# A decoder layer: values and side work split in halves between the pairs of attention products

**Profiler page.** The page is one execution under the profiler, slowest core; times in us unless marked ns, Lnnn a source line. Parts: engine busy times, 40 slices in busy tenths (PEclk is TensorE's granted clock), DMA queues, the critical chain, the costliest instruction groups (busy, mean ns, idle before and its releaser), DMA issues. The chain is left out here.

```text
span 942.5 us, 17671 instructions
## 1 busy us (share of the span) xinstructions
PE 855.8 (91%) x5232; PEld 514.9 (55%) x5232; DVE 656.9 (70%) x1551; ACT 592.9 (63%) x1259; POOL 320.9 (34%) x325
## 2 busy tenths in 40 slices
PE   4599999989999999998999999999984898999987
PEld 2223324435444543543544444336884898999987
DVE  3677678777868778878787787784683565666365
ACT  2236676666677567666666657787761676777654
POOL 1103221220264146226326403316275444455410
PEclk9669999999999999999999999999997999999999
DMA  3734942133135223314513613304423555454892
GB/s 115 166 61 110 201 117 74 40 96 69 44 113 100 50 79 102 96 51 131 79 44 119 132 47 98 123 2 140 135 74 85 146 170 164 137 147 125 230 231 95
DMA packets 103938, 102.15 MB, mean 108 GB/s; under 512 B 26646, under 2 KB 97558, under 8 KB 103574
## 3 DMA queue, kind: packets, MB, share of 16 engines
q1 hardware_dynamic: 91046, 78.93, 32.8%
q0 software_dynamic: 12800, 22.10, 8.4%
HBM read 59.68 MB, written 41.24 MB: 107 GB/s over the span
## 5 line engine op out<-in xcount | busy, mean ns | idle before, releaser
L1421 DVE TENSOR_REDUCE mneg<-bank 128x1 f32<-128x512 f32 x512 | 335.8, 683 | 112.1 <-PE bank L628 110.4
L1133 ACT ACTIVATE probs<-bank 128x512 f32<-128x512 f32 x512 | 284.2, 602 | 193.1 <-PE bank L683 191.6
L628 PE MATMUL bank<-KS,QS 96*128 96x512 bf16 x512 | 201.9, 396 | 25.8 <-DVE mneg L1421 15.2
L683 PE MATMUL bank<-QS,KS 98*128 98x512 bf16 x512 | 195.4, 384 | 2.3 <-ACT probs L1133 1.7
L696 PE MATMUL bank<-probs,VO 128*32 128x512 f32 x1024 | 136.4, 604 | 7.2 <-ACT o_sb L1079 6.7
L683 PEld LDWEIGHTS bank<-QS,KS 98*128 98x128 bf16 x512 | 50.5, 99 | 138.3 <-ACT probs L1133 74.6
L628 PEld LDWEIGHTS bank<-KS,QS 96*128 96x128 bf16 x512 | 50.1, 98 | 116.0 <-DVE mneg L1421 79.3
L2037 POOL DMA_INDIRECT y_rows<-yt,mt x72 | 69.0, 959 | 81.5 <-ACT yt L1317 81.2
L1970 POOL DMA_INDIRECT x_rows<-xn,rows_i x64 | 65.2, 1019 | 45.7 <-DVE rows_i L1629 27.7
L860 PE MATMUL bank<-w,xT 128*128 x432 | 71.9, 304 | 0.2 <-DVE xT L1873 0.2
L1960 POOL TENSOR_TENSOR rstd<-var,minus_half 128x4 f32<-128x4 f32 x16 | 17.7, 1109 | 154.3 <-DVE var L1484 154.3
(11 more groups left out here) (130 smaller groups left out, 1265.7 us busy)
## 6 DMA issues: line engine op xcount, KB each, us to landing
qk_parts<-parts SPq DMA_DIRECT2D x32, 384.0 KB, 2.5
QS<-qk_parts SPq DMA_DIRECT2D x192, 64.0 KB, 3.1
KS<-qk_parts SPq DMA_DIRECT2D x192, 64.0 KB, 3.1
xt<-x_rows SPq DMA_DIRECT2D x72, 128.0 KB
xs<-in_x SPq DMA_DIRECT2D x8, 512.0 KB, 5.7
x_turned<-xrT SPq DMA_DIRECT2D x8, 512.0 KB, 4.9
w<-in_w_t SPq DMA_DIRECT2D x2, 2048.0 KB, 9.8
got<-y_rows SPq DMA_DIRECT2D x8, 512.0 KB, 8.0
```

The costliest lines, as they stand in the source:

```text
L628: pe.matmul(bank[4 + n % 2][:], QS[par][0:KS_ROWS, m, q * P:(q + 1) * P], KS[par][0:KS_ROWS, m, :], start=True, stop=True).then_inc(mx_rea ...
L683: pe.matmul(bank[n % NSB][:], KS[par][0:KM_ROWS, h, kb * P:(kb + 1) * P], QS[par][0:KM_ROWS, h, :], start=True, stop=True).then_inc(s_read ...
L1133: act.activation(probs[:, s % 2, j, :], bank[(GH * s + j) % NSB][:], ACT.Exp, scale=HD ** -0.5).then_inc(exp_done, 1)
L1421: dve.tensor_reduce(mneg[:, g % 2, m % GH * TB + q:m % GH * TB + q + 1], bank[4 + n % 2][:], AX.X, ALU.max, negate=True).then_inc(max_done, 1)
```

**Old kernel.**

| | before |
|---|---|
| median of 3 runs (lowest, highest) | 943.18 us (939.56 to 947.55) |
| profiled execution | 944.33 us, span 942.5 us |
| TensorE matmul busy | 855.8 us (91%) |
| TensorE weight loads busy | 514.9 us (55%) |
| VectorE busy | 656.9 us (70%) |
| ScalarE busy | 592.9 us (63%) |
| GpSimd busy | 320.9 us (34%) |
| TensorE in 316 to 400 us (attention) | 79.92 us of 84.00 |
| VectorE in the same stretch | 67.95 us of 84.00 |
| granted TensorE clock there | 1.00 of full speed |

**Reference program.**

```python
x = x + _L0_attn_ref(_layernorm(x), qkv_w, qkv_b, proj_w, proj_b)   # 16 heads, softmax over 512 keys
x = x + _L0_xattn_ref(_layernorm(x), ctx, ctx)                      # 64 context rows
x = x + _L0_ffn_ref(_layernorm(x), w_router, w1, w2, ws1, ws2)      # top 2 of 8 experts + shared
```

**Modification.**

- `values` of the slot before are computed in two halves of 256 queries, the first behind pair 0, the second behind pair 2. The four heads stay side by side in each half, so there are eight matmuls of 256 columns in place of four of 512.
- Side work stands behind pairs 1 and 3. The projections (`project_qk`, `project_v`, `project_out`), the context logits and the router are cut in two, one part behind each; transposes stand behind pair 1 or pair 3 whole.
- From batch 1 on, V of the next batch is projected in slots 0 and 1 in place of 5 and 6, and VectorE copies it there too.

```diff
-            def values(b, par, s):
+            def values(b, par, s, halves=range(2)):
 ...
-                for j in range(GH):
-                    mm = pe.matmul(bank[6][32 * j:32 * j + 32, :], VO[par][:, kb, g * GH + j, :],
-                                   probs[:, kb % 2, j, :], start=(kb == 0), stop=(kb == TB - 1))
-                mm.then_inc(pv_done, 1)
+                for i in halves:
+                    q = slice(i * HB, (i + 1) * HB)
+                    for j in range(GH):
+                        mm = pe.matmul(bank[6][32 * j:32 * j + 32, q],
+                                       VO[par][:, kb, g * GH + j, :], probs[:, kb % 2, j, q],
+                                       start=(kb == 0 and i == 0),
+                                       stop=(kb == TB - 1 and i == 1))
+                if halves[-1] == 1:
+                    mm.then_inc(pv_done, 1)
 ...
                     for j in range(GH):
                         scores(b, par, s, j)
                         next(ahead, None)
-                        if j == 1:
+                        if j in (0, 2):
                             if s > 0:
-                                values(b, par, s - 1)
+                                values(b, par, s - 1, [j // 2])
                             elif prv:
-                                values(b - 1, 1 - par, SLOTS - 1)
-                            if prv2 and s == 10:
-                                in_end = count_rows(b - 2, in_end)
-                        if j == 2:
-                            if isinstance(b, int) and b == 0 and s < 4:
-                                in_mid = project_qk(1, s, in_mid)
-                            if prv2 and s in (2, 3):
-                                in_mid = front_transposes(b - 2, 1, s - 2, in_mid)
-                            if prv2 and s == 4:
-                                in_mid = router(b - 2, in_mid)
-                            if nxt and s in (5, 6):
-                                in_mid = project_v(b + 1, s - 5, in_mid)
-                            if nxt2 and s in (7, 8):
-                                in_mid = transposes(b + 2, s - 7, in_mid)
-                            if nxt2 and 9 <= s < 13:
-                                in_mid = project_qk(b + 2, s - 9, in_mid)
-                            if prv and s == 13:
-                                in_mid = context_logits(b - 1, in_mid)
-                            if prv and s == 14:
-                                in_mid = turn_probs(b - 1, in_mid)
-                            if prv and s == 15:
-                                in_mid = context_values(b - 1, 0, in_mid)
+                                values(b - 1, 1 - par, SLOTS - 1, [j // 2])
+                            continue
+                        if j == 1 and prv2 and s == 10:
+                            in_end = count_rows(b - 2, in_end)
+                        part = [j // 2]
+                        if isinstance(b, int) and b == 0 and s < 4:
+                            in_mid = project_qk(1, s, in_mid, part)
+                        if prv2 and s in (2, 3) and j == 1:
+                            in_mid = front_transposes(b - 2, 1, s - 2, in_mid)
+                        if prv2 and s == 4:
+                            in_mid = router(b - 2, in_mid, part)
+                        if nxt and s in ((5, 6) if isinstance(b, int) and b == 0 else (0, 1)):
+                            in_mid = project_v(b + 1, s % 5, in_mid, part)
+                        if nxt2 and s in (7, 8) and j == 1:
+                            in_mid = transposes(b + 2, s - 7, in_mid)
+                        if nxt2 and 9 <= s < 13:
+                            in_mid = project_qk(b + 2, s - 9, in_mid, part)
+                        if prv and s == 13:
+                            in_mid = context_logits(b - 1, in_mid, part)
+                        if prv and s == 14 and j == 1:
+                            in_mid = turn_probs(b - 1, in_mid)
+                        if prv and s == 15 and j == 1:
+                            in_mid = context_values(b - 1, 0, in_mid)
+                        if prv and s == 15 and j == 3:
+                            in_end = context_values(b - 1, 1, in_end)
+                        if prv and s in (7, 8):
+                            in_end = project_out(b - 1, s - 7, in_end, part)
+                        if prv and s in (11, 12) and j == 3:
+                            in_end = front_transposes(b - 1, 0, s - 11, in_end)
 ...
-                    if prv and s in (7, 8):
-                        in_end = project_out(b - 1, s - 7, in_end)
-                    if prv and s in (11, 12):
-                        in_end = front_transposes(b - 1, 0, s - 11, in_end)
-                    if prv and s == 15:
-                        in_end = context_values(b - 1, 1, in_end)
 ...
-                    if nxt and s in (5, 6):
-                        copy_v(b + 1, 1 - par, s - 5)
+                    if nxt and s in ((5, 6) if isinstance(b, int) and b == 0 else (0, 1)):
+                        copy_v(b + 1, 1 - par, s % 5)
```

More of the change, by code:

```diff
@@ L596, in transposes, with project_qk @@
                 return xnT_done, KD * a + k + 1
-            def project_qk(a, i, prev):
-                pe.wait_ge(xnT_done, KD * (a + 1))
-                misc_free(prev)
+            def project_qk(a, i, prev, ks=range(KD)):
+                if ks[0] == 0:
+                    pe.wait_ge(xnT_done, KD * (a + 1))
+                    misc_free(prev)
                 c = CHUNKS[i]
-                for k in range(KD):
+                for k in ks:
                     mm = pe.matmul(projected(a, i)[:], wqk[:, k, c * P:(c + 1) * P],
@@ L605, in project_qk, with project_v @@
                                    start=(k == 0), stop=(k == KD - 1))
+                if ks[-1] < KD - 1:
+                    return prev
                 mm.then_inc(qkmm_done, 1)
                 return qk_done, 4 * a + i + 1
-            def project_v(a, i, prev):
-                misc_free(prev)
-                for t in range(2):
+            def project_v(a, i, prev, ts=range(2)):
+                if ts[0] == 0:
+                    misc_free(prev)
+                for t in ts:
                     for k in range(KD):
@@ L615, in project_v @@
                                        wv[:, k, :], start=(k == 0), stop=(k == KD - 1))
+                if ts[-1] < 1:
+                    return prev
                 mm.then_inc(vmm_done, 1)
@@ L657, in turn_heads, with project_out @@
                 return oT_done, KD * b + k + 1
[L659 to L662, removed]
+            def project_out(b, i, prev, ts=range(2)):
+                if ts[0] == 0:
+                    pe.wait_ge(oT_done, KD * (b + 1))
+                    misc_free(prev)
+                for t in ts:
                     for k in range(KD):
@@ L684, in scores @@
                           QS[par][0:KM_ROWS, h, :], start=True, stop=True).then_inc(s_ready, 1)
-            def values(b, par, s):
+            def values(b, par, s, halves=range(2)):
                 g, kb = divmod(s, TB)
[L689 to L694, removed]
-                for j in range(GH):
-                    mm = pe.matmul(bank[6][32 * j:32 * j + 32, :], VO[par][:, kb, g * GH + j, :],
-                                   probs[:, kb % 2, j, :], start=(kb == 0), stop=(kb == TB - 1))
-                mm.then_inc(pv_done, 1)
+                if halves[0] == 0:
+                    pe.wait_ge(exp_done, 64 * b + 4 * s + 4)
+                    if s == 0:
+                        pe.wait_ge(v_done, 4 * (b + 1))
+                    if kb == 0 and not (isinstance(b, int) and b == 0 and s == 0):
+                        pe.wait_ge(o_done, NG * b + g)
+                for i in halves:
[7 more added lines that the diff above has]
+                    mm.then_inc(pv_done, 1)
             def front_transposes(a, r, k, prev):
@@ L708, in front_transposes, with context_logits @@
                 return f_T, KD * (2 * a + r) + k + 1
[L710 to L715, removed]
+            def context_logits(a, prev, halves=range(2)):
+                if halves[0] == 0:
+                    pe.wait_ge(f_T, KD * (2 * a + 1))
+                    pe.wait_ge(ctx_in, 32 * (a + 1))
+                    misc_free(prev)
+                for t in range(2 * halves[0], 2 * halves[-1] + 2):
                     for k in range(KD):
@@ L719, in context_logits @@
                                        start=(k == 0), stop=(k == KD - 1))
+                if halves[-1] < 1:
+                    return prev
                 mm.then_inc(lg_done, 1)
@@ L740, in context_values, with router @@
                 return x2_done, TB * a + 2 * i + 2
[L742 to L745, removed]
+            def router(a, prev, halves=range(2)):
+                if halves[0] == 0:
+                    pe.wait_ge(f_T, KD * (2 * a + 2))
+                    misc_free(prev)
```

(1 more changed line is left out.)

**Predicted.** The prediction took TensorE to set the pace in the attention stage. From 943 us it took 22 for idle time given back, added 27 for second blocks and 8 for work asked for too soon: 956 us, range 928 to 976.

**Effect.** The kernel now needs 2.4% more time.

| | before | after |
|---|---|---|
| median (lowest, highest) | 942.99 us (939.56 to 947.55) | 966.93 us (962.98 to 968.26) |
| profiled execution, span | 944.33 us, 942.5 us | 962.98 us, 961.1 us |
| period of a middle batch | 77.9 us | 80.2 us |

The ratio is 1.0244, 95% interval 1.0191 to 1.0297: the change makes the kernel slower by 24 us. The profiled execution of after is the fastest of its four, so its span shows 18.6 us of them.

The account below looks back on a forecast made before the run.

Parts of the forecast that it names:

- The price of a block: On TensorE, halved values pay twice the roughly 0.21 us to enter and leave four column strips: 27 us more over 128 slots.
- The idle time given back: Ahead of TensorE's maximum products: spreading pairs evenly returns most of 25.8 us idle, mainly released by VectorE's reduction; 22 us less.
- Work asked for too soon: Context probabilities' turning, first half's copied output and fresh norms' transposes come before what they wait for: 8 us more.
- The prediction's way to a faster kernel: Second half's entry hides behind the product ahead, hidden waits go: nearly 20 us back, about 925 us; faster by over 1%: 0.24.
- V's projection, moved from slots 5 and 6 to 0 and 1: The V projection in the attention slots only moves, with its copy; no term in the sum.

**Why the forecast of 956 us had the right direction and was too low.**

The forecast was 13 us slower; the kernel became 24 us slower. The main cause is the second block of values in every slot: entering and leaving the four column strips once more costs about 0.22 us, 128 times, some 29 us. With the values put back whole behind pair 0, the first of a slot's four pairs, and everything else as changed, the kernel took 934.3 us, 33 us less than with the halves and 1% less than before. So the halves turn a gain of some 9 us into a loss of 24.

- **The price of a block, forecast at 27 us: right.** From the start of the product ahead to the next score, a half takes 0.22 us more than the product and its own columns, a whole block 0.21. That makes (2 x 0.22 - 0.21) x 128 = 29 us. With both halves left together behind pair 1, the eight matmuls still took 1.00 us from the block's start to the next score, as the four did, and the kernel took 947.8 us, so the matmuls and weight loads aren't what costs. The Trainium skill says in TensorEngine Tiling (Array Packing), section Tiling Modes, Key Properties, that a change of tiling mode drains TensorE. The trace agrees as far as it goes: projections over all 128 rows and columns begin 0.22 us after a product and hand over without delay, while the four strips begin 0.31 us after it and hand over late. That a drain is the reason, no run here shows.
- **The idle time given back, forecast at 22 us: about right, by luck.** The page's 25.8 us of idle time ahead of the maximum products was taken as time that spreading the pairs would free. Only 15.2 us of it had VectorE as releaser; 8.3 us was a DMA at the start, which is still there (8.1 us), and 2.9 us of waits in the run-up to the first scores stayed too. In the slots (100 to 690 us) the profile's list of waits on maxima fell only from 11.0 to 2.1 us. But waits that the list leaves out, under overlapping records, fell as well. Counting, from the first score to the last turning of maxima, by how much each maximum product starts later than 0.21 us, the shortest such step, after the score ahead of it, gives 36.7 us before and 12.5 after: 24 us back. With the values whole behind pair 0 it gives 20, so some 17 of these 24 us come without the halves, from moving the block and from splitting and moving the side work, and only some 8 from the halves, which cost 29. The halves alone, with the side work in its old places, brought nothing back: 41.1 us by the same count, and the kernel took 992.7 us.
- **Work asked for too soon, forecast at 8 us: the term that came out too small.** In the list the waits on the context probabilities, on the values copied out of PSUM and on the fresh norms (`px`, `o_sb`, `xn`) grew by 5.4, 3.6 and 1.8 us, 10.8 together. Putting the turning of the probabilities and the fresh norms' transposes behind pair 3 made the kernel 958.0 us, 9 us less. "A little over 1 us a batch" was a guess where the distance from the end of the logits to that turning could have been read.
- **The sum.** 29 - 24 + 11 = 16 us, and the two profiled spans differ by 18.6. So of the 11 us that the forecast was short, the three terms hold 3, and 2.6 are in none of them. The medians show some 5 us more, which no trace here places: the profiled execution of the changed kernel was the fastest of its four. One wait that varies by as much, for a load of maxima early in the kernel, takes 0.3 us in the trace of the kernel before, 1.0 in that of the changed one, and up to 3.9 in those of the other kernels; that it is the missing part is not shown.
- **The prediction's way to a faster kernel, about 925 us,** supposed that the second half's entry would hide behind the product ahead of it. It doesn't: the halves behind pair 0 and behind pair 2 cost alike. Without the second block the kernel does come out faster, at 934.3 us.
- **V's projection, moved from slots 5 and 6 to 0 and 1, forecast to change nothing: right as far as the times tell.** Back in slots 5 and 6 the kernel took 968.7 us against 966.9, within the noise.

**What to carry to other kernels.**

A block of matmuls on column strips has a price for entering and leaving, about 0.22 us here, and the same for four matmuls of 256 columns, four of 512 and eight of 256: where TensorE sets the pace, put strip work together and use divisible full-array work to keep other pairs apart. Before work is divided or moved forward, read for each piece how long before it the engine ends what it waits for: moving one block here, whole, from behind pair 2 to behind pair 0 was worth 46.5 us, more than the 24 us of waits on VectorE that the change gave back. An idle total of the page mixes stages: split it by stretch before it becomes a term of a sum.

**What the runs showed that was not expected.**

The place of one whole block of values, behind pair 2 or behind pair 0, all else equal, makes 980.9 or 934.3 us. The matmuls are the same, and neither kernel has the second block. Behind pair 2 the block no longer stands between the side work behind pair 3 and that behind pair 1, which so comes sooner after the work of ScalarE and VectorE that it needs: TensorE's waits for side work (px, xn, xnT, qk, VO and mparts) come to 41.4 us in place of 7.1, those on maxima to 11.8 in place of 2.4, and only those on o_sb are less, 0.7 in place of 10.5. Together that is 34 of the 40 us between the two spans (975.5 and 935.1). So taking the second block away pays only where the waits don't grow by more.

The price of a block isn't that of column strips alone. The context values use 64 of the 128 rows, and their timeline, after, shows a like pattern:

```profile
365.44 0.38 PE L634 MATMUL bank<-KS,QS 96*128 96x512 bf16 x1
365.75 1.13 PE L753 MATMUL bank<-ctxN,pT 64*128 64x256 f32 x4
366.81 0.39 PE L692 MATMUL bank<-QS,KS 98*128 98x512 bf16 x1
```

They too begin 0.31 us after the product, and two float32 matmuls of 256 columns, 0.88 us by their passes, take 1.06 us until the next score. A projection's last float32 matmul of 256 columns hands over 0.22 us after its start, theirs after 0.31. A narrow output alone brings no such price: the turnings of maxima, 16 columns on all 128 rows, begin 0.22 us after the product and hand over as fast as full-width transposes of 128 columns do, after 0.11 us.
